# Integer tokens and weights transposed by DMA instead of on TensorE, and first weights loaded as rows

**Trace summary.** One profiled execution on the slowest core, in us unless ns is written; L12 is line 12 of the kernel. 1 busy time (PEld: TensorE's weight loads), 2 busy tenths in 40 slices (PEclk: granted clock), 3 DMA queues, 4 the chain that ended last, 5 costly groups with the idle time before them and its releaser, 6 DMA issues.

```text
span 3689.7 us, 53937 instructions; the slowest of 8 cores (3651.2 to 3689.7 us)
## 1 busy us (share of the span) xinstructions
PE 3547.4 (96%) x16949; PEld 1641.6 (44%) x17232; DVE 2547.1 (69%) x3185; ACT 1943.7 (53%) x1820; POOL 145.6 (4%) x93
## 2 busy tenths in 40 slices
PE   6999999999999999997999999999999999999998
PEld 2444444444444443443444444444444444444444
DVE  2336888888888887787777787787777655536352
ACT  2008999999999997233455455555555431001010
POOL 0220000000000000221000000000000000000000
PEclk9999999999999999999999999999999999999999
DMA  7511232211111114554454455455454338778683
GB/s 247 171 57 32 61 73 60 50 38 35 38 35 38 35 32 160 146 153 163 139 190 158 161 164 172 150 177 185 150 167 151 122 124 290 234 260 276 238 292 116
DMA packets 206657, 511.30 MB, mean 139 GB/s; under 512 B 45360, under 2 KB 144048, under 8 KB 177456
## 3 DMA queue, kind: packets, MB, share of 16 engines
q1 hardware_dynamic: 201392, 482.66, 39.7%
q0 software_dynamic: 4992, 25.17, 3.9%
HBM read 430.06 MB, written 111.28 MB: 147 GB/s over the span
## 4 chain that ended last, share of the span: by engine, by line
PE 74%; DVE 9%; DMA 6%; issue 6%; ACT 3%; SPq 1%; POOL 1%; DVEq 0%; another core or an unknown queue 0%; ACTq 0%; POOLq 0%
PE pS L1152 17%; PE pV L948 11%; PE pS L929 11%; PE pS L1188 8%; PE pV L1152 8%; PE pM L848 6%; PE pV L1188 4%; PE pS L824 2%; PE pS L809 2%; DMA xt<-x_own 1%; DVE qsc L1580 1%; DMA slab<-w2T_d 1%; DMA hraw<-h_d 1%; ACT w2q L1928 1%; PE pM L1083 1%
## 5 line engine op out<-in xcount | busy, mean ns | idle before, releaser
L1854 ACT ACTIVATE pring<-pS,betaM 128x1024 bf16<-128x1024 f32 x1024 | 1097.0, 1114 | 90.0 <-PE pS L929 79.1
L1152 PE MATMUL pS<-xqT,wT 128*128 128x512 bf16 x3687 | 834.7, 382 | 11.2 <-DVE xt L1522 6.1
L929 PE MATMUL pS<-qh,k_fm 128*128 128x512 bf16 x1994 | 598.5, 380 | 7.1 <-ACT pring L1854 2.4
L948 PE MATMUL pV<-pring,v_tm 128*128 128x512 bf16 x2012 | 595.4, 379 | 9.8 <-DVE pvraw L1360 7.6
L1152 PEld LDWEIGHTS pS<-xqT,wT 128*128 128x128 bf16 x3776 | 369.3, 99 | 437.0 <-issue 20.8
L1887 ACT ACTIVATE wqh<-wraw,c 128x2048 f16<-128x2048 f32 x88 | 334.4, 3801 | 153.4 <-DVE wraw L1465 153.4
L1152 PE MATMUL pV<-xqT,wT 128*128 128x512 bf16 x1816 | 412.6, 383 | 2.2 <-issue 0.4
L1188 PE MATMUL pS<-slab,hq 128*128 128x512 bf16 x1848 | 404.6, 380 | 5.0 <-DMA slab<-w2T_d 5.0
L848 PE MATMUL pM<-xo,wq 128*128 128x512 bf16 x1007 | 377.4, 381 | 3.9 <-DMA wq<-wqb 2.8
L1416 DVE TENSOR_TENSOR tree<-pring 128x2048 bf16<-128x2048 bf16 x256 | 312.3, 1220 | 34.5 <-ACT pring L1854 22.8
L948 PEld LDWEIGHTS pV<-pring,v_tm 128*128 128x128 bf16 x2048 | 198.1, 98 | 253.0 <-issue 22.6
(11 more groups left out here) (136 smaller groups left out, 3086.9 us busy)
## 6 DMA issues: line engine op xcount, KB each, us to landing
wraw<-w1b SPq DMA_DIRECT2D x88, 1024.0 KB, 5.4
slab<-w2T_d SPq DMA_DIRECT2D x128, 704.0 KB, 9.8
w2raw<-w SPq DMA_DIRECT2D x16, 2816.0 KB, 10.8
h_d<-hst SPq DMA_DIRECT2D x176, 256.0 KB, 5.6
hraw<-h_d SPq DMA_DIRECT2D x32, 1408.0 KB, 10.2
stg<-xb SPq DMA_DIRECT2D x32, 1024.0 KB, 6.2
w2T_d<-w2Ts SPq DMA_DIRECT2D x16, 1408.0 KB, 8.9
wq<-wqb POOLq DMA_DIRECT2D x32, 512.0 KB, 5.5
```

Source lines behind the costliest of these rows:

```text
L929: i = e.matmul(m.pS[k % 2][:, th * 512:(th + 1) * 512], key, m.qh[n % 2][:, th * 512:(th + 1) * 512], start=True, stop=True)
L948: i = e.matmul(m.pV[:, th * 512:(th + 1) * 512], val, m.pring[:, sl + th * 512:sl + (th + 1) * 512], start=(j == 0), stop=(j == NS - 1))
L1152: i = e.matmul(pGU[s % 3][:, gu * 512:(gu + 1) * 512], m.wT[p % 2][gu][:, c * 128:(c + 1) * 128], m.xqT[:, c * T + k * 512: c * T + (k + 1 ...
L1854: e.activation(m.pring[:, (k % 12) * TG:(k % 12 + 1) * TG], m.pS[k % 2][:], AF.Exp, bias=m.betaM[n % 2][:, kb:kb + 1], scale=1.0).then_inc ...
```

**Old kernel.**

| | us |
|---|---|
| median of 3 runs | 3692.06 |
| lowest of them | 3691.79 |
| profiled execution, its own time | 3691.32 |
| its span (slowest core) | 3689.7 |
| TensorE busy (PE) | 3547.4, 96% |
| VectorE busy (DVE) | 2547.1, 69% |
| ScalarE busy (ACT) | 1943.7, 53% |
| first product: first matmul starts / last one starts | 1713.3 / 3047.4 |
| DMA share from 2200 to 2500 us | 0.51, 168 GB/s |

**Reference program.**

```python
# x = layernorm(x + attention(x)); then x = layernorm(x + ffn(x))
def _quant_dequant(v, axis):
    scale = jnp.max(jnp.abs(v), axis=axis, keepdims=True) / QMAX
    scale = jnp.maximum(scale, EPS)
    q = jnp.clip(jnp.round(v / scale), -QMAX, QMAX)
    return q * scale
...
xq = _ste(x, axis=-1)               # _ste: value of _quant_dequant
w1q = _ste(w_gate_up, axis=-1)      # [2 * 5632, 2048]
gate_up = jnp.einsum('bsh,oh->bso', xq, w1q)
gate, up = (gate_up[..., :I], gate_up[..., I:])
h = jax.nn.silu(gate) * up
hq = _ste(h, axis=-1)
w2q = _ste(w_down, axis=-1)         # [2048, 5632]
return jnp.einsum('bsi,oi->bso', hq, w2q)
```

**Change tried.** The first weights are loaded as rows, with a feature on each partition, so that the maximum is one VectorE reduction and the scale is applied per partition by ScalarE as it rounds. VectorE subtracts the rounding constant in SBUF into bf16 integers, and SyncE issues transposing DMAs from SBUF to SBUF: one for each token tile and first-weight tile (128x2048), four for each second-weight block (128x1408). The transposes on TensorE and their copies out of PSUM go. The last token tile's integers, the order of the weight work over the steps and some SBUF places move as well. The diff, cut to its core:

```diff
-        self.w1_d = dram("w1b", [2 * NI, 128, C])
+        self.w1_d = dram("w1", [2 * I, C])
...
+        def turn_w1(r):
+            if r >= 2 * NI:
+                return
+            p = r // 2
+            e.wait_ge(v_wi, r + 1)
+            if p >= 2:
+                e.wait_ge(p_gu, tile_done[p - 2])
+            if r == 2:
+                e.wait_ge(a_x2, NT)
+            e.dma_start_transpose(
+                out=m.wT[p % 2][r % 2][:].rearrange("p (c o) -> p c o",
+                                                    o=128),
+                in_=m.wqi[qbuf(r)][:]).then_inc(tr_w1[r % 2], 16)
+
+        def turn_x(tt):
+            o = m.xqT[:, tt * 128:]
+            e.wait_ge(v_xi, tt + 1)
+            e.dma_start_transpose(
+                out=bass.AP(o.tensor, o.offset,
+                            [[o.ap[0][0], 128], [T, NC], [1, 128]]),
+                in_=m.q16i[tt % 2][:]).then_inc(tr_x[tt % 2], 16)
+
+        def turn_w2(b, j):
+            e.wait_ge(v_w2i, b + 1)
+            if j == 0 and b:
+                e.wait_ge(st_w2, 16 * b)
+            e.dma_start_transpose(
+                out=m.w2Ts[:, j * W2C:(j + 1) * W2C].rearrange(
+                    "p (c o) -> p c o", o=128),
+                in_=m.w2qi[:, j * W2C:(j + 1) * W2C]).then_inc(tr_w2, 16)
...
+            elif s >= 4 and p < L - 1:
                 if k == 0:
                     load_w1(2 * p + 6)
+                if k == 1:
+                    turn_w1(2 * p + 2)
+                    load_w1(2 * p + 7)
                 if k == 2:
-                    load_w1(2 * p + 7)
+                    turn_w1(2 * p + 3)
...
             for b, i in w2_at.get(s, ()):
                 if i == 2:
                     load_w2(b + 1)
+                if 4 <= i < 8:
+                    turn_w2(b, i - 4)
                 if i == 8:
-                    e.wait_ge(v_w2e, 6 * b + 6)
+                    e.wait_ge(tr_w2, 64 * (b + 1))
...
-            if tt:
-                x_transposes(tt - 1)
...
-                if k == 0:
-                    w_max(2 * p + 3)
-                if k == 1:
-                    w_row(2 * p + 3)
...
-                if i > 2:
-                    w2_batch(b, i - 3)
...
-                e.wait_ge(v_wT, 2 * p + gu + 1)
+                e.wait_ge(tr_w1[gu], 16 * (p + 1))
...
+            e.reduce_max(q, m.wraw[rbuf(r)][:], axis=AX.X,
+                         apply_absolute_value=True).then_inc(v_wm, 1)
...
+        def w_int(r):
             if r >= 2 * NI:
                 return
-            p = r // 2
+            b = qbuf(r)
             e.wait_ge(a_w16, r + 1)
...
+            e.tensor_scalar(m.wqi[b][:], m.wq16[b][:], 1536.0, None,
+                            ALU.subtract).then_inc(v_wi, 1)
...
-            e.wait_ge(v_wml, r + 1)
+            e.wait_ge(v_is1, r + 1)
...
-                e.wait_ge(v_wT, before + 1)
+                e.wait_ge(tr_w1[before % 2], 16 * (before // 2 + 1))
...
+            e.activation(m.wq16[qbuf(r)][:], m.wraw[rbuf(r)][:], AF.Identity,
+                         bias=m.c1536[:],
+                         scale=m.qsc[:, 4 + r % 4:5 + r % 4]).then_inc(
                              a_w16, 1)
```

More of the change, by code:

```diff
@@ L53, in host_consts @@
                 mask=np.ascontiguousarray(mask),
-                ident_f=np.eye(128, dtype=np.float32),
-                ident_h=np.eye(128, dtype=np.float32).astype(np.float16))
+                ident_f=np.eye(128, dtype=np.float32))
 def host_beta(cfg, core_half):
@@ L198, in __init__ @@
         self.x2b = at("x2b", R3 + 71680, C, BF16)
-        self.rows_tmp = at("rows_tmp", R3 + 18432, 512, F32)
+        self.q16i = [at("q16i0", R3 + 63488, C, BF16),
+                     at("q16i1", R3 + 67584, C, BF16)]
+        self.rows_tmp = at("rows_tmp", R3 + 57344, 512, F32)
         self.wraw = ([at("wraw0", R3, C, F32)] +
@@ L206, in __init__ @@
                      at("wqh1", R3 + 28672, C, F16)]
+        self.wqi = [at("wqi0", R3 + 8192, C, BF16),
+                    at("wqi1", R3 + 28672, C, BF16)]
         self.wT = [[at("wT00", R3 + 12288, C, BF16),
@@ L219, in __init__ @@
                     for i in range(4)]
[L220 to L229, removed]
         self.w2raw = at("w2raw", 24576, I, F32)
         self.w2q16 = at("w2q16", 47104, I, F16)
+        self.w2qi = at("w2qi", 47104, I, BF16)
         self.gt = [at(f"gt{i}", 58368 + i * 2048, 512, F32)
@@ L313, in _program @@
         for i in range(9):
-            w2_at.setdefault(w2s0[b] + i + (i > 2), []).append((b, i))
+            w2_at.setdefault(w2s0[b] + i, []).append((b, i))
+    W2C = NI // 4 * 128
     seq = [(tg, ob, hf) for tg in range(NT // 4) for ob in range(NOB)
@@ L335, in qbuf_before, with w1_rows @@
         return {0: None, 1: 0, 2: 1, 3: None}.get(r, r - 2)
+    def w1_rows(r):
+        row = r // 2 * 128 + r % 2 * I
+        return slice(row, row + 128)
     tree_l0, tree_add, tree_root, root_buf = {}, {}, {}, {}
@@ L403, in _program @@
     st_w2 = m.sem("st_w2")
+    tr_x = m.sems("tr_x", 2)
+    tr_w1 = m.sems("tr_w1", 2)
+    tr_w2 = m.sem("tr_w2")
     st_h = m.sems("st_h", 4)
@@ L470, in _program @@
     v_isx = m.sem("v_isx")
-    v_xT = m.sem("v_xT")
+    v_xi = m.sem("v_xi")
     v_xc = m.sem("v_xc")
@@ L474, in _program @@
     v_wm = m.sem("v_wm")
-    v_wx = m.sem("v_wx")
     v_s1 = m.sem("v_s1")
     v_is1 = m.sem("v_is1")
-    v_wml = m.sem("v_wml")
-    v_wT = m.sem("v_wT")
+    v_wi = m.sem("v_wi")
     v_w2s = m.sem("v_w2s")
-    v_w2e = m.sem("v_w2e")
+    v_w2i = m.sem("v_w2i")
     v_gt = m.sem("v_gt")
@@ L637, in sync @@
                 load_w2(0)
+            if tt:
+                turn_x(tt - 1)
             e.wait_ge(a_x2, tt + 1)
@@ L651, in sync @@
                 load_w1(1)
+            if tt == 11:
+                turn_w1(0)
+            if tt == 15:
+                turn_w1(1)
         def store_h(s):
@@ L690, in sync @@
             ee = s - (NST - 8)
-            if s == 2:
+            if s == 0:
+                turn_x(NT - 1)
                 load_w1(6)
-            elif s >= 4 and ee < 0:
+            elif s == 1:
+                turn_w1(2)
+                load_w1(7)
+            elif s == 2:
+                turn_w1(3)
+            elif s >= 4 and p < L - 1:
                 if k == 0:
                     load_w1(2 * p + 6)
+                if k == 1:
+                    turn_w1(2 * p + 2)
+                    load_w1(2 * p + 7)
                 if k == 2:
-                    load_w1(2 * p + 7)
+                    turn_w1(2 * p + 3)
+            if ee == 0:
+                turn_w1(2 * L)
+                turn_w1(2 * L + 1)
             for b, i in w2_at.get(s, ()):
@@ L857, in q_turn @@
             if n == 0 and th == 0:
-                e.wait_ge(ld_tab, 64)
+                e.wait_ge(ld_tab, 48)
             e.wait_ge(v_qp, 2 * n + th + 1)
@@ L994, in tensor @@
             values(NK - LAG + i)
[L997 to L1009, removed]
         def x_row(k, tmp, ps):
@@ L1018, in x_row @@
             i.then_inc(p_xr, 1)
[L1021 to L1039, removed]
         e.wait_ge(ld_wo, 16)
@@ L1102, in row @@
                 e.wait_ge(a_row, job)
+            else:
+                wait_free(1)
             for j in range(4):
@@ L1110, in tensor @@
             ee = s - (NST - 8)
[L1111 to L1115, removed]
-                if k == 0:
-                    w_max(2 * p + 3)
-                if k == 1:
-                    w_row(2 * p + 3)
[L1120 to L1130, removed]
-                if i > 2:
-                    w2_batch(b, i - 3)
-            for gu in range(2):
[L1134 to L1139, removed]
-                e.wait_ge(v_wT, 2 * p + gu + 1)
+            for gu in range(2):
+                e.wait_ge(tr_w1[gu], 16 * (p + 1))
                 if gu == 0:
@@ L1149, in tensor @@
                     if p == 0:
-                        e.wait_ge(v_xT, 2 * (k * 4 + 3) + 2)
+                        e.wait_ge(tr_x[0], 32 * (k + 1))
+                        e.wait_ge(tr_x[1], 32 * (k + 1))
                 for c in range(NC):
@@ L1432, in absmax @@
                 return
+            q = m.qsc[:, r % 4:r % 4 + 1]
             e.wait_ge(ld_w1[rbuf(r)], 16 * w1_load[r])
[L1434 to L1449, removed]
+            e.reduce_max(q, m.wraw[rbuf(r)][:], axis=AX.X,
+                         apply_absolute_value=True).then_inc(v_wm, 1)
+            e.wait_ge(v_wm, r + 1)
             e.tensor_scalar(m.s1a[:, r:r + 1], q, 1.0 / 127.0, 1e-8,
@@ L1453, in w_scale, with x_int @@
             if r >= 4:
-                e.wait_ge(a_wsp, r - 3)
+                e.wait_ge(a_w16, r - 3)
             e.reciprocal(m.qsc[:, 4 + r % 4:5 + r % 4],
                          m.s1a[:, r:r + 1]).then_inc(v_is1, 1)
-        def quant(r):
+        def w_int(r):
             if r >= 2 * NI:
                 return
-            x = m.wraw[rbuf(r)][:].rearrange("p (i k) -> p i k", i=128)
-            rw = m.wrow(r)[:]
```

(212 more changed lines are left out.)

40 lines of the change are left out of this document (3 added, 37 removed).

**After the run.** Run time went down by 2.4%.

| | before | after |
|---|---|---|
| undisturbed runs, us | 3691.79, 3692.06 | 3599.15 to 3608.17 (4 runs, median 3601.52) |
| ratio to before, 95% interval | | 0.9758 (0.9735 to 0.9782) |
| profiled execution, time / span, us | 3691.32 / 3689.7 | 3608.17 / 3606.5 |

A ratio of 0.9758 is a gain of 2.4% of 3691.9 us, or 89 us (80 to 98); the two profiled executions lie 83 us apart, as the one after is the slowest of its four. Two further runs of before were disturbed (3979.23 and 4328.36 us) and are left out of the ratio.

What follows compares the result with a forecast made beforehand. TensorE was taken to set the time of the first feed-forward product. Gains of 92 us there and 13 us in the stage before, 105 us together, gave a forecast of 3590 us, range 3565 to 3740.

Steps and rivals of the forecast that it cites:

- the sum of the gains: Whole kernel: 92 us in the first feed-forward product's stage and 13 us in the stage before, 105 us in all.
- one term of 34 us: First feed-forward product: TensorE's idle time of 34.2 us ahead of the maxima goes with the removed fp32 transposes.
- The second weights' transposes: First feed-forward product: 704 transposes leave TensorE, 88 batches of eight at 0.44 us, 39 us.
- 7.24 us for a whole step: First feed-forward product: time from one step's start to the next, with a row transpose and eight weight transposes.
- The fp32 transposes for maxima and scales: First feed-forward product: 172 recorded fp32 transposes leave TensorE at 0.11 us each, 19 us.
- The token stage: Before the first product: 256 token transposes worth 14 us and 11.3 us idle time, counted half, 13 us.
- VectorE and ScalarE are not the limit: Both engines lose work too, and neither is the limit; no gain was booked for this.
- fits: SyncE's queue: 168 transposing DMAs added; four steps, some 28 us, need about three transfers of 512 KB.
- The strongest way to the other side: SyncE's queue: about 12 us per 512 KB, blocking loads; kernel about 3,940 us; slower by over 2% had chance 0.30.

**Why the prediction was right in its cause and too high in its sum.**

The kernel became 89 us faster mainly because TensorE, which sets the pace of the first feed-forward product, no longer has the transposes in its in-order queue. Over eight cores that product fell from 1333.6 to 1262.9 us: TensorE's own work in it fell by 70.2 us, and its waiting stayed at 37 us. The predicted 3590 us stood against 3601.5 measured; the sum of the gains said 105 us, the runs 89. That it came so near is partly luck: one term of 34 us was worth nothing, and the work in this product fell by 12 us more than it was priced at.

- The second weights' transposes were priced from a timeline at 0.44 us for eight, 39 us in all. That held: with 704 bf16 matmuls of the same shape put back, which wait for nothing, TensorE's work grew by 37.1 us, and the kernel went from 0.976 to 0.985 of the kernel before. (The prediction's 7.24 us for a whole step was misread, as one matmul was missing from the record; the step took 7.46 us. No term of the sum rests on it.)
- The fp32 transposes for maxima and scales were priced at 0.11 us each to the next entry, 19 us, and not at the 0.28 us that each lasts. That held too: 164 of them put back added 16.5 us of work.
- The token stage, ahead of the first product, was to give 13 us, half of what its transposes and waits were priced at; it gave 13.2. The half was a guess, no run tested it, and in the runs with work or waits put back only in the product this stage took 242.1 to 246.1 us, so the close agreement may be luck.
- That VectorE and ScalarE are not the limit held: both lost work (2547.1 to 2297.4 us busy, 1943.7 to 1747.9), and when TensorE's entries were put back without theirs, the prices above came back.
- The step that failed is the sentence that 34.2 us of TensorE's idle time, ahead of the transposes for the maxima, "goes with them", together with the one that a transposing DMA "fits". The old waits did go, but the product has 35.6 us of new ones, for weight tiles that come through transposing DMAs. So the term of 34.2 us was worth about nothing net: TensorE waited 37.5 us in this product before and 37.0 after. It had been checked that the transfers fit on average, four steps against three transfers; it had not been asked what stands ahead of each in SyncE's order at the start. There the second weight tile's transposing DMA stood behind another one, and that one behind five loads of 6,912 KB: 25 us in one wait on the slowest core. Of the 13.1 us of waits for weight tiles that came later, 10.9 lay behind loads of second-weight blocks, 2,816 KB each, in the same queue; no run moved those. With the two at the start put ahead of the loads the waits for weight tiles fell to 12.5 us, the product to 1252.3 us and the kernel to 0.9735 (0.9712 to 0.9759) of before; 10 us of waiting reappeared, because the last token tile's transposing DMA had become the one behind the loads. With that ahead as well the product took 1246.9 us, and the third weight tile had the place.
- The missing 34 us were partly made good: TensorE's work fell by 70 us, where the two groups of transposes had been priced at 58 in this product. The traces show where the 70 went, added up from the start of one TensorE entry to the start of the next with idle time taken out, as means of eight cores. The second weights' transposes had taken 41.4 us, the fp32 ones 21.7 and the last token tile's, priced with the token stage, 1. The other 6 us are the product's own matmuls: against their undisturbed pace they had lost 14.9 us before and lost 8.8 after, most of it at the lower granted clock. The put-back entries by themselves took 40.2 and, for 164, 18.1 us; the work grew by 37.1 and 16.5 because the product's own matmuls then lost 5.7 and 7.3 us instead of 8.8.

The old waits had brought the clock down: right behind 72 of the 88 waits at the maxima (11 on each core) it was at the lower of its two levels, 1.2 GHz, as on TensorE before, after a wait of 2.65 us:

```profile
1788.05 0.30 PE L1028 MATMUL pM<-idf,wmx 128*128 128x128 f32 x1 [2.65 <-ACT wrow L1877]
1788.29 1.01 PE L1083 MATMUL pM<-idf,w2q 128*128 128x128 f16 x8
1789.09 8.35 PE L1152 MATMUL pV<-xqT,wT 128*128 128x512 bf16 x31
```

The granted clock was 0.83 from 1785 to 1795 us and 0.50 from 1789 to 1791; the batch cost 0.80 us to the next entry instead of 0.44, and the 31 matmuls took 8.35 us instead of 7.07. So the idle time of before cost TensorE more than itself, which the prediction did not price. A run with 11 shorter waits put back, 2.1 us in the median instead of 2.8, lowered the clock behind 19 of 88 and cost 0.3 us each beyond themselves; it does not repeat the old ones.

The strongest way to the other side, transposing DMAs so slow that SyncE's queue sets the pace of the product, did not come: a weight tile's took 7.2 us to land in the median, where 12 us of queue time for each would have made the kernel slower. But the DMA engines' busy share went from 0.50 to 0.89, so little room is left on them. From 1760 to 2860 us, before and after (window, us; busy us of PE, PEld, DVE, ACT and POOL; granted clock, DMA share, GB/s):

```profile
1760.00:2860.00 1100.00, 1071.51 (x5391) 519.29 (x5497) 848.74 (x1050) 585.99 (x528) 0.00 (x0) 0.99 0.50 164
```

```profile
1760.00:2860.00 1100.00, 1078.89 (x4908) 489.28 (x5007) 682.79 (x879) 444.46 (x407) 0.00 (x0) 1.00 0.89 232
```

**What to carry to other kernels.**

When an in-order engine sets the pace, price what leaves its queue by the distance to the next entry in the timeline, not by the durations of single instructions: 0.44 us for eight transposes and 0.11 us for an fp32 one held within a tenth. When work moves to DMAs, a transfer that fits on average is not enough: look at the order of the issuing queue where a stage begins, and put the small transfer that the next matmul needs ahead of the bulk loads. Expect only part of the wait back: here the next transfer behind the loads took over some of it each time (37.0 us of idle time to 24.8 with the first move, to 20.7 with the second). Do not book idle time as gained until it is known what the engine would wait for next, and look in the trace at the granted clock behind a wait before taking the wait's length for its whole cost.

**What the runs showed of the hardware.**

A transposing DMA holds the issuing SyncE far longer than a plain one. In the first product of the changed kernel, on the slowest core, a plain issue took 0.46 us in the median (at most 3.8; elsewhere in the kernel single ones took up to 17.2), a weight tile's transposing one 1.8 to 14.0 us, median 5.2, and a token tile's took up to 20.75 us behind large loads; what follows in SyncE's order is held as well. It depends on the place: the second weight tile's took 3.26 us behind that token tile's.

It also takes more of the DMA engines than its bytes say. The queue's line (packets, MB, share of 16 engines' span), before and after:

```profile
q1 hardware_dynamic: 201392, 482.66, 39.7%
```

```profile
q1 hardware_dynamic: 509728, 560.25, 54.2%
```

The 77.6 MB that came in are 308,336 packets, and 302,976 of them have 256 bytes. Going by the durations of the packets in the traces, those of 256 bytes took 452 us more of all 16 engines than before, some 24 ns each: 172 GB/s, where the queue before had 482.66 MB in 1465 us, 330 GB/s. A plain packet of 256 bytes took 20 ns before, so by these durations most of it goes with the size of the packets. The rest of the queue's packets took 39 us longer than before; why is not shown. The Trainium skill, "DMA: Bandwidth & Descriptors", section "Latency and other measured facts", gives a transposing DMA an effective 261 GB/s where its middle dimension is not contiguous, and some 350 to 400 where it is; the 172 GB/s measured here are less than either.
